# A transformer block with routed experts: the work between attention and experts is walked tile by tile inside the attention loop, and expert weights come from memory for each slot tile

**Trace summary.** One profiled execution on the slowest core, in us unless ns is written; L12 is line 12 of the kernel. 1 busy time (PEld: TensorE's weight loads), 2 busy tenths in 40 slices (PEclk: granted clock), 3 DMA queues, 4 the chain that ended last, 5 costly groups with the idle time before them and its releaser, 6 DMA issues.

```text
span 242.6 us, 6393 instructions
## 1 busy us (share of the span) xinstructions
PE 215.1 (89%) x2107; PEld 175.9 (73%) x2107; DVE 155.2 (64%) x501; ACT 138.3 (57%) x420; POOL 125.3 (52%) x258
## 2 busy tenths in 40 slices
PE   6789999999999999999749998157999999999980
PEld 6667777877777777777525685035999999999970
DVE  2589868787777868687527466853555665555812
ACT  2388879879898989989802413203455444455300
POOL 2754463745556553525243523167477777775303
PEclk9799999999999999999997999558999999999998
DMA  6697132150606600000000000812121111122053
GB/s 192 239 325 244 39 111 108 14 205 3 217 5 179 212 3 1 4 0 4 0 3 0 1 3 0 155 22 52 27 45 45 44 49 45 45 41 38 14 175 87
DMA packets 12609, 18.17 MB, mean 75 GB/s; under 512 B 1823, under 2 KB 8227, under 8 KB 12578
## 3 DMA queue, kind: packets, MB, share of 16 engines
q1 hardware_dynamic: 10738, 14.64, 19.2%
q0 software_dynamic: 1408, 2.58, 4.9%
q10 hardware_dynamic: 432, 0.54, 0.6%
HBM read 14.07 MB, written 4.01 MB: 75 GB/s over the span
## 4 chain that ended last, share of the span: by engine, by line
PE 73%; DVE 11%; DMA 5%; POOL 4%; issue 2%; ACT 2%; POOLq 1%; SPq 0%; DVEq 0%; ACTq 0%
PE bank L905 15%; PE bank L752 11%; PE bank L742 9%; PE bank L724 8%; PE bank L782 8%; PE bank L915 7%; PE bank L726 6%; DMA pt_sb<-planes 2%; PE bank L759 2%; DMA vec_sb<-vectors 2%; DVE stats L969 1%; POOL row_in_tile L523 1%; PE bank L833 1%; DMA slot_sb<-table,slot_row 1%; PE bank L846 1%
## 5 line engine op out<-in xcount | busy, mean ns | idle before, releaser
L602 ACT ACTIVATE p_sb<-bank,neg_max 128x257 f32<-128x257 f32 x128 | 59.1, 475 | 17.1 <-DVE neg_max L1044 17.0
L1044 DVE TENSOR_REDUCE neg_max<-bank 128x1 f32<-128x257 f32 x128 | 46.7, 418 | 6.4 <-PE bank L742 6.0
L905 PE MATMUL bank<-slot_ft,w_now 128*128 128x128 f32 x368 | 47.5, 276 | 0.9 <-ACT w_now L661 0.6
L905 PEld LDWEIGHTS bank<-slot_ft,w_now 128*128 128x128 f32 x368 | 44.6, 192 | 1.4 <-issue 0.9
L456 POOL TENSOR_TENSOR o_half<-o_masked 128x64 f32<-128x64 f32 x32 | 10.2, 320 | 48.7 <-DVE o_masked L1073 48.7
L611 ACT ACTIVATE pt_sb<-bank 128x512 f32<-128x512 f32 x64 | 35.0, 612 | 0.3 <-PE bank L752 0.3
L752 PE MATMUL bank<-ident,p_sb 128*128 128x128 f32 x256 | 33.3, 273 | 0.8 <-ACT pt_sb L611 0.8
L536 POOL DMA_INDIRECT planes<-y_sb,y_row x21 | 23.4, 1113 | 14.3 <-DVE slot_meta L1219 8.1
L752 PEld LDWEIGHTS bank<-ident,p_sb 128*128 128x128 f32 x256 | 28.9, 141 | 1.4 <-ACT p_sb L602 1.1
L515 POOL DMA_INDIRECT slot_sb<-table,slot_row x23 | 22.6, 982 | 8.9 <-issue 6.7
L1265 DVE TENSOR_TENSOR hid_ft<-silu_sb,bank 128x512 f32<-128x512 f32 x23 | 15.8, 688 | 16.4 <-PE bank L905 16.4
(11 more groups left out here) (179 smaller groups left out, 319.4 us busy)
## 6 DMA issues: line engine op xcount, KB each, us to landing
w_sb<-w SPq DMA_DIRECT2D x8, 512.0 KB, 4.6
ctx_sb<-ctx_keys SPq DMA_DIRECT2D x7, 512.0 KB, 3.8
wo_sb<-wo SPq DMA_DIRECT2D x8, 256.0 KB, 5.1
table<-rows_tok SPq DMA_DIRECT2D x2, 520.0 KB
planes<-zero_rows SPq DMA_DIRECT2D x2, 512.0 KB, 7.0
pt_sb<-planes SPq DMA_DIRECT2D x4, 256.0 KB, 4.8
out<-norm_tok SPq DMA_DIRECT2D x2, 256.0 KB, 2.3
x_tok<-x SPq DMA_DIRECT2D x1, 448.0 KB, 4.9
```

The source lines that it names most:

```text
L602: act.activation(p_sb[b % 2][:, g, :], s_bank[g][:, 0:SKV], ACT.Exp, bias=neg_max[b % 2][:, g:g + 1], accum_out=sum_last[:, 0, b, g:g + 1] ...
L905: last = pe.matmul(bank[2 * m + s % 2][:, tile(c)], w01_now[s % 2][:, m, tile(c)], slot_ft[s % 2][:], start=True, stop=True)
L1044: dve.tensor_reduce(neg_max[b % 2][:, g:g + 1], s_bank[g][:, 0:SKV], AX.X, ALU.max, negate=True).then_inc(max_ready, 1)
```

**Starting point.**

| | us |
|---|---|
| median of 3 runs (lowest, highest) | 244.88 (244.38, 245.54) |
| the profiled execution | 244.34 |
| its span in the trace | 242.6 |
| TensorE busy | 215.1 (89%) |
| VectorE busy | 155.2 (64%) |
| ScalarE busy | 138.3 (57%) |
| GpSimd busy | 125.3 (52%) |

**Task.**

```python
# x (32, 32, 128): 1024 tokens, 8 token tiles of 128; ctx (32, 257, 128); all float32
x = x + xattn(layernorm(x), ctx)        # 16 heads of 8, softmax over 257 keys, biases, @ wo.T
u = layernorm(x)                        # then over the 32 tokens t of each batch:
xf = concat([u[:, :1], u[:, 1:] @ WB.T]);  xb = concat([u[:, 1:] @ WBf.T, u[:, -1:]])
# xf of token t from u[t]; xb of token t from u[t + 1], of the last token u itself
gamma = sigmoid(xf @ w1.T + xb @ w2.T + b)
x = x + gamma * (xf + xb) + (1 - gamma) * u
h = layernorm(x)                        # routed experts: E = 8, top 2, D = 128, F = 512
weights, selected = top_k(h @ gate_kernel, 2);  weights = softmax(weights)
out_c = (silu(h @ w0[e]) * (h @ w1[e])) @ wo[e]   # e = selected[c], c = 0, 1
x = x + weights[0] * out_0 + weights[1] * out_1
```

**Modification.** Each token tile's chain (output product, norm, turn, mix, norm, turn, logits, top two, ranks) is run at fixed batches of the attention loop, from 7 batches behind the tile's first on, in free columns of the score banks. The last two tiles end theirs behind the loop and among the first slot tiles. Rows are scattered by GpSimd to blocks of 128 rows by expert in a larger table, which is cleared first. The slot tiles are planned in three parts: 3 tiles once token tiles 0 to 4 are counted, 2 more after tile 5, the other 18 after tile 7. SyncE reads expert and block numbers, and loads the expert's gate and up weights (512 KB) and the block for each slot tile; the copies by ScalarE and VectorE, the inversion and the gathers are gone. The mix is four accumulating products with the gate's columns folded in, and the sigmoids are written with tanh.

```diff
+W_BUFS = 3
-TABLE_ROWS = TOPK * TOK
+BLOCKS = E * (TOK // 128)
+TABLE_ROWS = (BLOCKS + 1) * 128
-KV_BUFS, CTX_BUFS = 4, 3
+KV_BUFS, CTX_BUFS = 5, 3
+STAGES = ((4, 3), (5, 2), (NT - 1, SLOT_TILES - 5))
...
+        WO_AT, TURN_AT, MIX_AT, ROW_TURN_AT, LOGITS_AT, RANKS_AT = 7, 8, 9, 10, 11, 13
@@ SyncE
+            for k, (last_tile, tiles) in enumerate(STAGES):
+                sp.wait_ge(plan_ready, k + 1)
+                for s in range(first_slot_tile[k], first_slot_tile[k + 1]):
+                    expert = sp.value_load(tile_expert[0:1, s:s + 1], min_val=0, max_val=E - 1)
+                    if s >= W_BUFS:
+                        sp.wait_ge(up_half_done, s - W_BUFS + 1)
+                    sp.dma_start(w01_now[s % W_BUFS][:], w01[bass.ds(expert, 1)].rearrange("e p m f -> (e p) m f")
+                                 ).then_inc(w01_in[s % W_BUFS], 16)
+                    if s == first_slot_tile[k]:
+                        for i in range(stored, last_tile + 1):
+                            sp.wait_ge(rows_stored[i], 16 * TOPK)
+                        stored = last_tile + 1
+                    if s >= SLOT_BUFS:
+                        sp.wait_ge(slot_turned, s - SLOT_BUFS + 1)
+                        sp.wait_ge(meta_kept, s - SLOT_BUFS + 1)
+                    number = sp.value_load(tile_block[0:1, s:s + 1], min_val=0, max_val=BLOCKS)
+                    sp.dma_start(slot_sb[s % SLOT_BUFS][:], blocks[bass.ds(number, 1)].rearrange("n p r -> (n p) r")
+                                 ).then_inc(slot_in[s % SLOT_BUFS], 16)
@@ GpSimd
+            def tile_root(nth, i):
+                pool.wait_ge(tile_var_ready[nth], i + 1)
+                pool.tensor_tensor(tile_rstd[:, nth, i:i + 1], tile_var[:, nth, i:i + 1], minus_half[:, 0:1], ALU.pow
+                                   ).then_inc(tile_root_ready[nth], 1)
+            def edges(i):
+                pool.wait_ge(u_ready, i + 1)
+                pool.wait_ge(side_ready, SIDE)
+                if i >= 2:
+                    pool.wait_ge(mix_done, i - 1)
+                u, after, first, last = (f[i % 2][:].rearrange("p (k q) -> p k q", q=SQ)
+                                         for f in (u_ft, next_ft, first_ft, last_ft))
+                pool.tensor_copy(first[:, :, 0:1], u[:, :, 0:1])
+                pool.tensor_copy(last[:, :, SQ - 1:SQ], u[:, :, SQ - 1:SQ])
+                pool.tensor_copy(after[:, :, 0:SQ - 1], u[:, :, 1:SQ]).then_inc(edges_ready, 1)
+            def count_experts(i):
+                pool.wait_ge(top_ready, i + 1)
+                pool.wait_ge(side_ready, SIDE)
+                own(pool.tensor_tensor(chosen[:, i, :], pick[:, 0, i, :], pick[:, 1, i, :], ALU.add))
+                if i >= 1:
+                    pool.wait_ge(chosen_ready, i)
+                pool.tensor_tensor(chosen_before[:, i + 1, :], chosen_before[:, i, :], chosen[:, i, :], ALU.add
+                                   ).then_inc(chosen_ready, 1)
+            def store_rows(i):
+                pool.wait_ge(top_tanh_ready, i + 1)
+                for c in range(TOPK):
+                    own(pool.tensor_scalar(rows_tok[:, i, c, D:D + 1], top_tanh[:, i:i + 1], (0.5, -0.5)[c], 0.5,
+                                           ALU.mult, ALU.add))
+                pool.wait_ge(rows_normed, i + 1)
+                pool.wait_ge(slot_ready, i + 1)
+                if i == 0:
+                    pool.wait_ge(table_cleared, 16 * len(CLEAR_PARTS))
+                for c in range(TOPK):
+                    pool.indirect_dma_start(table, bass.IndirectOffsetOnAxis(slot_at[:, i, c:c + 1], 0),
+                                            rows_tok[:, i, c, :], None).then_inc(rows_stored[i], 16)
@@ ScalarE, in the loop over batches
+                if at(b, TURN_AT + 1) is not None:
+                    unturned(at(b, TURN_AT + 1), s_bank[3][:, C_TURN])
+                if at(b, MIX_AT + 1) is not None:
+                    take_mix(at(b, MIX_AT + 1), s_bank[3])
+                if at(b, ROW_TURN_AT + 1) is not None:
+                    row_features(at(b, ROW_TURN_AT + 1), s_bank[3][:, C_TURN])
...
-            def gate_weights(s):
...
@@ TensorE
+            def output_product(i, dst):
+                pe.wait_ge(att_ready, i + 1)
+                pe.matmul(dst[:, C_WO], att_ft[:, tile(i)], w_sb[:, W_O], start=True, stop=True).then_inc(wo_done, 1)
+            def turn_normed(i, dst):
+                pe.wait_ge(normed, i + 1)
+                pe.transpose(dst[:, C_TURN], norm_tok[:, i, :], ident[:]).then_inc(turn_done, 1)
+            def mix(i, dst):
+                pe.wait_ge(u_ready, i + 1)
+                pe.wait_ge(mix_w_ready, 5)
+                pe.matmul(dst[:, C_MIX], u_ft[i % 2][:], mix_u[:], start=True, stop=False)
+                pe.wait_ge(edges_ready, i + 1)
+                pe.matmul(dst[:, C_MIX], first_ft[i % 2][:], mix_first[:], start=False, stop=False)
+                pe.matmul(dst[:, C_MIX], last_ft[i % 2][:], mix_last[:], start=False, stop=False)
+                pe.matmul(dst[:, C_MIX], next_ft[i % 2][:], mix_next[:], start=False, stop=True).then_inc(mix_done, 1)
+            def turn_rows(i, dst):
+                pe.wait_ge(rows_normed, i + 1)
+                pe.transpose(dst[:, C_TURN], rows_tok[:, i, 0, 0:D], ident[:]).then_inc(row_turn_done, 1)
+            def gate_logits(i, dst):
+                pe.wait_ge(gate_in, 16)
+                pe.wait_ge(row_ft_ready, i + 1)
+                pe.matmul(dst[:, C_LOGITS], row_ft[i % 2][:], gate_sb[:], start=True, stop=True).then_inc(logits_done, 1)
+            def ranks(i, dst):
+                pe.wait_ge(side_ready, SIDE)
+                pe.wait_ge(chosen_ready, i + 1)
+                if counted(i):
+                    pe.matmul(dst[:, C_COUNTS], ones[:], chosen_before[:, i + 1, :], start=True, stop=True)
+                pe.matmul(dst[:, C_RANKS], ones[:], chosen_before[:, i, :], start=True, stop=False)
+                pe.matmul(dst[:, C_RANKS], before[:], chosen[:, i, :], start=False, stop=True).then_inc(ranks_done, 1)
             for b in range(B):
                 if b + 1 < B:
                     scores(b + 1)
-                if b + 2 < B:
-                    keys_values(b + 2)
+                    if at(b, WO_AT) is not None:
+                        output_product(at(b, WO_AT), s_bank[1])
+                    if at(b, LOGITS_AT) is not None:
+                        gate_logits(at(b, LOGITS_AT), s_bank[1])
+                    if at(b, TURN_AT) is not None:
+                        turn_normed(at(b, TURN_AT), s_bank[3])
+                    if at(b, MIX_AT) is not None:
+                        mix(at(b, MIX_AT), s_bank[3])
+                    if at(b, ROW_TURN_AT) is not None:
+                        turn_rows(at(b, ROW_TURN_AT), s_bank[3])
+                    if at(b, RANKS_AT) is not None:
+                        ranks(at(b, RANKS_AT), s_bank[1])
+                else:
+                    pe.wait_ge(kv_ready, B)
+                    output_product(NT - 2, bank[6])
+                if b == 0:
+                    keys_values(2)
+                elif b + 3 < B:
+                    keys_values(b + 3)
                 turn_probs(b)
                 if b >= 1:
                     weigh_values(b - 1)
                 else:
                     head_queries(1, o_bank[:, 0:384])
+                    keys_values(3)
...
+            def between_halves(s):
+                if s == 0:
+                    turn_rows(NT - 2, bank[4])
+                elif s == 1:
+                    mix(NT - 1, bank[4])
+                elif s == 2:
+                    turn_rows(NT - 1, bank[4])
+                elif s == 3:
+                    pe.wait_ge(logits_kept, NT)
+                    ranks(NT - 1, bank[6])
+            def behind_halves(s):
+                if s == 0:
+                    pe.wait_ge(row_ft_ready, NT - 1)
+                    turn_normed(NT - 1, bank[4])
+                    pe.wait_ge(ranks_read, NT - 2)
+                    pe.wait_ge(counts_kept, nth_count(NT - 3))
+                    gate_logits(NT - 2, bank[6])
+                elif s == 1:
+                    pe.wait_ge(logits_kept, NT - 1)
+                    ranks(NT - 2, bank[6])
+                elif s == 2:
+                    pe.wait_ge(ranks_read, NT - 1)
+                    gate_logits(NT - 1, bank[6])
+                elif s == 5:
+                    residual_ahead()
@@ VectorE
+            def add_output(i, src):
+                dve.wait_ge(wo_done, i + 1)
+                dve.wait_ge(xbo_ready, i + 1)
+                dve.tensor_tensor(x1_tok[:, i, :], src[:, C_WO], x1_tok[:, i, :], ALU.add).then_inc(x1_ready, 1)
+            def statistics(nth, i, src):
+                own(dve.bn_stats(tile_stats[:, nth, i, :], src))
+                own(dve.bn_aggr(tile_mean_var[:, nth, i, :], tile_stats[:, nth, i, :]))
```

(177 more changed lines are left out.)

596 lines of the change are left out of this document (257 added, 339 removed).

**Estimate beforehand.** TensorE was taken to bound both loops, with 43.5 us of serial work between. 43.5 - 20 - 9 left 14.5 us gained, less 12 in the slot loop: net gain 2.5 us, so 242.4 us, range 230 to 254.

**After the run.** The edit cost 17.5% of the run time.

| | before | after |
|---|---|---|
| median, us (lowest, highest; 10 runs each) | 244.6 (243.34, 245.65) | 290.85 (286.15, 294.05) |
| ratio, 95% interval | | 1.175 (1.170 to 1.181) |
| the profiled execution, us | 244.34 | 295.14 |
| its span | 242.6 | 293.3 |
| TensorE busy | 215.1 | 234.8 |

By the medians the kernel is 46 us slower. So counted the change costs 43 us, while the stretches of the profiled execution add up to 50.7 us more than those of before. TensorE's busy time grew by 19.7 us, much of it at the lower clock, the other engines' by less or not at all.

What follows compares the result with a forecast made beforehand.

Steps and rivals of the forecast that it cites:

- The cost in the attention loop: Attention loop: VectorE's excess plus waits in order, 3.5 us for each of six token tiles, 20 us lost.
- the waits in order: Attention loop: VectorE waits for GpSimd's roots, TensorE for rows to turn; as much again as the 1.8 us excess per tile.
- Added products: Attention loop, TensorE: seven or eight small products more per token tile, about 1.8 us.
- VectorE's excess: Attention loop: some 25 added operations, near 5 us a tile, against 3.2 us of room; excess 1.8 us.
- The middle: Between the loops: serial work of 43.5 us shrinks to about 9 us from last attention product to first gate product.
- The plan: Behind the attention loop: plan 0 on VectorE, 18 steps at 0.24 us, before 512 KB of weights land in 4.6 us.
- The slot loop: Loop over slot tiles: plan 2 with its load, and delayed hidden products, cost 12 us in all.
- plan 2 and a weight load: Slot loop: 3.4 + 4.6 us, covered only by slot tile 4's 2.8 us, so 5 us lost.
- delayed hidden products: Slot tiles 0 to 3: plan 1 and token tile 7's chain, some 30 VectorE steps, delay hidden products by 7 us.
- The steady tiles: Slot loop: later weight loads fit, two tiles ahead being 5.6 us against 4.6; no loss.
- The strongest way to the other side: Attention loop: VectorE and waits in order cost 5 us a tile, 30 us instead of 20; kernel takes 252 us.
- added work fills the loop: Attention loop, theory B of the experiments: added work of VectorE and TensorE fills the loop; no chance given.

**Why the prediction was wrong.**

**The measured outcome and its main cause.** A gain of about 2.5 us had been forecast, 242.4 us with a range of 230 to 254. The change made the kernel 46 us slower by the medians (290.85 us against 244.6). By the ratio of 1.175 it is 43 us, 287.4 us, and from that figure the differences below are counted. The main cause is the attention loop. With a token tile's chain woven in it ends 60 us later in the profiled execution, and its cycle of four batches goes from 13.3 to 20.2 us at first and 23.9 later. The engines work in fixed orders and wait for each other there. Moving three small pieces of GpSimd's work in its order, with no work taken from any engine, gave 13.6 us back (273.81 us, cycle 18.8). Taking the statistics and roots of both norms out of six tiles' chains as well gave another 17.4 us (256.37 us, cycle 16.0).

**The cost in the attention loop: the step that failed.** It was put at 3.5 us a tile, 1.8 us of it because VectorE's added work was held to be more than its free time, and as much again for the waits in order; 20 us in all. It was 7 us a tile in the first two full cycles of the profiled execution and 9.8 to 10.7 in the next three. Set beside the kernel with the edge copies alone moved, whose cycle of 20.8 us ran at a clock of 1.00, the 10.6 us of the longest cycles come apart by TensorE's busy and idle time:

- Waits: TensorE, busy without a break before, is idle for 4.1 us. The forecast had 1.8 us.
- Added products: about 2.9 us (16.2 us busy at full clock against 13.3). The forecast had worked out 1.8 us for them, but did not put them into the sum, although TensorE had no free time to hide them in.
- The lower clock behind the waits: about 3.6 us (19.8 us busy against 16.2). The forecast did not have it. In the first two full cycles it was about 1.4 us. That a full clock would save as much is not shown, see below.
- VectorE's excess, half of the forecast sum, was none. Its work grew by 3.5 to 4 us a cycle and not 5, and it was free for 9.8 of 23.9 us. Free time in a stretch is no room for a chain that goes over four engines and back to one that works in order.

**Why the waits were so long.** They had been named (VectorE for GpSimd's roots, TensorE for turned rows) but priced as if each were there once and short. Three things were left out.

- What stands ahead in GpSimd's order. The edge copies take 0.6 us, but stood behind a product of 1.91 us, and TensorE was idle for 2.48 us. The root stood behind two scatters of about 1 us each. With the edges alone moved ahead the kernel took 284.3 us, 3.1 less and not clear of noise; with the scatters alone moved back 283.2, 4.1 less; with both 283.1, 4.3 less, where 30 to 50 had been expected. A wait that is taken away hands TensorE to the next in its order: here the ranks, whose counts stood behind the same 1.91 us product, and for which TensorE then idled 1.47 us. Only moving the counts too freed the loop, by 9.3 us more.
- The banks shared between scores and side products. The maxima wait until TensorE has written the side product, so a wait of TensorE becomes one of VectorE at once (3.46 us in the kernel with both moves) and then of ScalarE, whose exponentials waited 60.1 us in all against 17.0. No run has separate banks, so what the sharing adds to the time is not shown.
- The length of the chain itself. With GpSimd's order mended, statistics, root and norm still lie between TensorE's product and its turn. Leaving the statistics and roots out gave 2.8 us a cycle, where VectorE is busy with them for about 1.2 us (0.28, 0.18 and 0.15 us, twice).

After that 16.0 us a cycle remain against 13.3, and TensorE is busy for 15.55 of them: what is left is nearly all added products, at about 2.2 us a tile not far from the 1.8 worked out.

**The clock: not in the forecast, and its share is open.** Behind the wait for the edges the granted clock fell from 1.00 to 0.50 for 6 us of work. The Trainium skill, TensorE: Matmul & The Clock Gate, part 1, says that "the default state is throttled, and activity releases the throttle"; by that rule, the trace agrees in its direction (idle, then 0.50, then 1.00 again under work). Idle products put into the two waits held the clock at 1.00 in the window from 88 to 136 us. In the profiled executions the last attention product then came 6.8 us earlier and the stretch behind took 4.0 us more; in the time of the kernel nothing was gained (288.1 us against 287.4). So a loop at full clock, with all its waits, still ends 53 of the 60 us late: the low clock alone does not explain the loss. What it would give without the idle products' own work stays open.

**The middle: right.** The serial work between the loops was to shrink from 43.5 us to about 9, and did from 43.8 to 8.2 us. That the number fits so well is in part luck. The plan (18 steps, put at 4.3 us) began with the last attention product, at 182.52 us, and took 2.6. The reads by SyncE ahead of the first weight load, 1.0 us up to its issue at 186.13, and the load of the tile's rows, issued behind it at 187.43, were not in the sum.

**The slot loop: right in kind, half the size.** 12 us were forecast, 26 came. The delay before slot tile 5 was charged with plan 2 and a weight load, 5 us, and 7 us for delayed hidden products; it was 20.3 us, and 20.1 in the trace of the kernel with three moves. The chain shows the way: plan 1 (from 196.3), the last token tile's norm and ranks, its two scatters on GpSimd, of which the last starts at 213.96, 2.30 us to land, then 3.35 us for the load of the slot tile's rows, which may only start then. The scatter and the rows' load behind it were not in the sum, and together are longer than the weight load that was. No run was made on this part, so its sizes are read from the trace and not tested. The steady tiles were said to fit. The weights did, but the rows, issued behind them by SyncE, came late: with rows first, tiles 5 to 22 took 49.3 us in place of 53.1 in the traces, though the whole kernel gained only 2.0 us, not clear of noise.

**The strongest way to the other side** was that VectorE and the waits in order cost 5 us a tile. That is half of what the longest cycles lost, and of the two only the waits were real. That added work fills the loop is refuted as the main cause, since at equal work the time went from 287.4 to 273.8 us; as a part it stands, with TensorE's 2.2 to 2.9 us a tile.

**What to carry to other kernels.**

When a chain over several engines is woven into a loop, write for each of its waits what stands ahead of the awaited piece in that engine's order, and charge that, not the piece. Work added to an engine that has no free time goes into the sum in full; free time on another engine is no allowance. Put the small pieces for which the bottleneck engine waits ahead of long ones. After mending one wait look at the same batch again before judging: here two moves together gave 4.3 us and looked like a refutation, and with the third it was 13.6, since the wait moves to the next one in line.

**What the runs showed of the hardware.**

- The GpSimd product of 128x1024 float32 took 1.91 us, and an issue of a row scatter about 1 us of GpSimd, whereas the copies and counts behind them took 0.2 to 0.3 us each. The Trainium skill, GPSIMD Engine Reference, section 3.1, gives a `tensor_tensor` add in float32 as 1.96 times slower there than on VectorE; no run here moved the product, so that is not shown.
- The granted clock fell to 0.50 behind TensorE's wait of 2.48 us for the edges. It was held at 1.00 by products of no use, without a gain in the whole that this run can show, and with the edges moved ahead it was 1.00 over two whole cycles in which TensorE was still idle for 4.6 us each.
- The load of 65 KB of slot rows took 3.92, 4.30 and 4.28 us the three times it stood on the chain of the changed kernel's steady slot tiles (from 241.40, 256.40 and 266.12 us), where SyncE issued it right behind a 512 KB weight load; the median over all 23 was 3.0 us.
